# State-space convolution and a gated LoRA layer: B and its bias loaded later, warm-up products in three places

**Profile.** The page is one execution under the profiler, slowest core; times in us unless marked ns, Lnnn a source line. Parts: engine busy times, 40 slices in busy tenths (PEclk is TensorE's granted clock), DMA queues, the critical chain, the costliest instruction groups (busy, mean ns, idle before and its releaser), DMA issues.

```text
span 339.4 us, 8175 instructions
## 1 busy us (share of the span) xinstructions
PE 310.1 (91%) x2908; PEld 233.9 (69%) x2908; DVE 215.2 (63%) x763; ACT 158.8 (47%) x321; POOL 3.7 (1%) x20
## 2 busy tenths in 40 slices
PE   0147998979999999999999999999999999999996
PEld 0024975846868696868777786869686877868664
DVE  7985679886666758576666666674867465433232
ACT  3996498468254444628272644445372422201000
POOL 4000000000000000000000000000000000000000
PEclk9999999997999999999999999999999999999999
DMA  7937956156845757382918375574829192813011
GB/s 261 412 110 242 323 171 253 41 179 230 281 164 184 260 171 273 112 317 85 324 71 277 143 237 204 183 258 143 299 86 350 67 297 94 308 67 124 2 62 62
DMA packets 33201, 65.58 MB, mean 193 GB/s; under 512 B 7386, under 2 KB 9562, under 8 KB 33180
## 3 DMA queue, kind: packets, MB, share of 16 engines
q1 hardware_dynamic: 33180, 65.30, 55.7%
HBM read 55.81 MB, written 8.68 MB: 190 GB/s over the span
## 4 chain that ended last, share of the span: by engine, by line
PE 79%; DVE 13%; DMA 4%; issue 2%; ACT 2%; DVEq 0%; SPq 0%
PE lin L576 48%; PE conv L553 26%; PE lin L597 4%; DVE w_lo L683 2%; DMA toep<-kernels 2%; DMA kernels<-k_parts 1%; ACT w_hi L432 1%; DVE y_lo L1004 1%; PE k_sums L526 1%; DVE y L683 1%; DMA rate<-rates 1%; DVE res L683 1%; PE z_turned L586 1%; DVE ex_p L683 1%; DVE sm_n L683 0%
## 5 line engine op out<-in xcount | busy, mean ns | idle before, releaser
L576 PE MATMUL lin<-w_hi,y_hi 128*128 128x364 f16 x384 | 122.6, 319 | 0.1
L576 PE MATMUL lin<-w_hi,y_lo 128*128 128x364 f16 x384 | 122.4, 319 | 0.0
L576 PE MATMUL lin<-w_lo,y_hi 128*128 128x364 f16 x384 | 122.2, 318 | 0.0
L553 PE MATMUL conv<-x_hi,toep 128*128 128x256 f16 (+7 forms) x1024 | 103.9, 229 | 3.2 <-DMA toep<-kernels 2.2
L553 PE MATMUL conv<-x_lo,toep 128*128 128x256 f16 (+7 forms) x512 | 96.4, 228 | 0.0
L553 PEld LDWEIGHTS conv<-x_hi,toep 128*128 128x128 f16 x1024 | 80.3, 99 | 8.5 <-DVE x_lo L867 4.4
L576 PEld LDWEIGHTS lin<-w_hi,y_lo 128*128 128x128 f16 x384 | 37.4, 97 | 22.4 <-issue 0.3
L683 DVE SCALAR_TENSOR_TENSOR y<-conv,y_scale,mask 128x256 f32<-128x256 f32 x64 | 28.0, 479 | 38.9 <-PE conv L553 38.8
L438 ACT ACTIVATE y_hi<-y 128x1024 f16<-128x1024 f32 x16 | 16.9, 1056 | 76.3 <-DVE y L683 76.3
L576 PEld LDWEIGHTS lin<-w_hi,y_hi 128*128 128x128 f16 x384 | 37.5, 98 | 20.8 <-issue 0.5
L576 PEld LDWEIGHTS lin<-w_lo,y_hi 128*128 128x128 f16 x384 | 37.6, 98 | 20.4 <-issue 0.3
(11 more groups left out here) (158 smaller groups left out, 270.8 us busy)
## 6 DMA issues: line engine op xcount, KB each, us to landing
toep<-kernels SPq DMA_DIRECT2D x32, 1024.0 KB, 8.0
xc<-x_cols SPq DMA_DIRECT2D x16, 512.0 KB, 3.8
res<-x_rows SPq DMA_DIRECT2D x16, 512.0 KB, 9.5
out<-res SPq DMA_DIRECT2D x15, 512.0 KB, 2.8
w_raw<-weights SPq DMA_DIRECT2D x4, 1092.0 KB, 8.4
kernels<-k_parts SPq DMA_DIRECT2D x64, 4.0 KB, 1.4
swapped<-wave SPq DMA_DIRECT2D x24, 32.0 KB, 2.4
b_raw<-lora_b SPq DMA_DIRECT2D x1, 512.0 KB, 15.1
```

What stands on the lines that cost most here:

```text
L553: mm = pe.matmul(conv[h // 2][:, h % 2, d:BLOCKS], toep[:, u, h, part, d * P:(d + 1) * P], x[:, u, h, 0:n], start=(d == 0 and part == 0 an ...
L576: mm = pe.matmul(lin[c][:, 0:CH], first[:, u, k], second[:, k, c * CH:(c + 1) * CH], start=(k == 0 and first is y_hi and second is w_hi), ...
```

**Timings so far.**

| what | value |
|---|---|
| time, median of 3 runs (lowest to highest) | 338.01 us (337.02 to 340.16) |
| profiled execution: its time, its span | 341.2 us, 339.4 us |
| busy: PE, DVE, ACT | 310.1 us (91%), 215.2 us (63%), 158.8 us (47%) |
| gate_bias issued at, us to landing | 7.37 us, 13.0 |
| b_raw issued at, us to landing | 7.89 us, 15.1 |
| first warm-up: start, length, products | 23.14 us, 1.89 us, 4 |
| second warm-up: start, length, products | 25.20 us, 2.72 us, 6 |
| DVE sum of w_squares | 31.08 us |
| ACT b_hi from b_raw | 53.04 us |

**Computes.**

```python
def _get_kernel(log_dt, C, log_A_real, A_imag, length):
    Cc = C[..., 0] + 1j * C[..., 1]
    dt = jnp.exp(log_dt)
    A = -jnp.exp(log_A_real) + 1j * A_imag
    dtA = A * dt[:, None]
    P = dtA[:, :, None] * jnp.arange(length, dtype=jnp.float32)
    Cs = Cc * (jnp.exp(dtA) - 1.0) / A
    return 2.0 * jnp.einsum('hn,hnl->hl', Cs, jnp.exp(P)).real

def cond(u, length, log_dt, C, log_A_real, A_imag, D):      # u: (32, 64, 1024)
    mask = (jnp.arange(1024) < length[:, None]).astype(u.dtype)
    u_m = u * mask[:, None, :]
    kernel = _get_kernel(log_dt, C, log_A_real, A_imag, 1024)
    y = causal_convolution(u_m, kernel)                     # by FFT, first 1024 of 2048
    return (y + u_m * D[:, None]) * mask[:, None, :]

def ffn(h, W, b, A, B, gate_w, gate_b):                     # ranks 8, 16, 32, 64
    out = jnp.einsum('bsd,od->bso', h, W) + b
    x = h.reshape(-1, 1024)
    probs = jax.nn.softmax(x @ gate_w.T + gate_b, axis=-1)
    weights, selected = jax.lax.top_k(probs, 1)
    weights = weights / jnp.sum(weights, axis=-1, keepdims=True)
    lora = jnp.stack([x @ A[:r].T @ B[:, :r].T for r in RANKS], axis=1)
    return out + pick(lora, selected) * weights

out = x + ffn(cond(x, itok, ...), W, b, A, B, gate_w, gate_b)
```

**Change tried.** B (`b_raw`) and the tensor with B and the bias (`bias_raw`, three transfers) are issued behind the stores and Toeplitz rows of tiles 0 and 1, and ahead of x of tile 2; the gate's bias keeps its place. The warm-up has 13 products instead of 10: 4 after the first `sum_reach`, 4 after the second `sum_waves`, 5 ahead of the first convolution.

```diff
--- before.py
+++ after.py
@@ -29,7 +29,7 @@
 CH = COLS // 3
 Z0 = LENGTH - 2 * CH
 KROW = P + LENGTH
-WARM_UP = (4, 6)
+WARM_UP = (4, 4, 5)
 APART = 4
 HALF = RMAX
 LAST = 96
@@ -318,16 +318,16 @@
             load_x(1, 1)
             sp.dma_start(len_i[:], lengths.partition_broadcast(P)).then_inc(len_in, 16)
             sp.dma_start(gate_bias[:], gate_b.partition_broadcast(P)).then_inc(gate_in, 16)
+            sp.wait_ge(pad_out, 16)
+            store_kernels(0)
+            load_toep(0, 0)
+            store_kernels(1)
+            load_toep(1, 1)
             sp.dma_start(b_raw[:], lora_b).then_inc(b_in, 16)
             sp.wait_ge(bias_zeroed, 1)
             sp.dma_start(bias_raw[0:HALF], lora_b[0:HALF]).then_inc(bias_in, 16)
             for row in (HALF, LAST):
                 sp.dma_start(bias_raw[row:row + 1], bias.partition_broadcast(1)).then_inc(bias_in, 16)
-            sp.wait_ge(pad_out, 16)
-            store_kernels(0)
-            load_toep(0, 0)
-            store_kernels(1)
-            load_toep(1, 1)
             load_x(2, 0)
             load_x(3, 1)
             store_kernels(2)
@@ -641,12 +641,13 @@
             pe.matmul(k_bound_sum, ones[:], k_sizes[:], start=True, stop=True).then_inc(bound_done, 1)
             sum_waves(0, 0)
             sum_reach(0)
+            warm_up(WARM_UP[0])
             swap_waves(1, 1)
             sum_waves(1, 1)
-            warm_up(WARM_UP[0])
+            warm_up(WARM_UP[1])
             sum_reach(1)
             sum_squares(1, 1)
-            warm_up(WARM_UP[1])
+            warm_up(WARM_UP[2])
             convolve(0, 0)
             convolve(1, 1)
             first_linear()
```

**Outcome.** Run time went down by 0.86%.

| | before | after |
|---|---|---|
| median (17 runs each) | 340.07 us | 336.79 us |
| lowest to highest | 337.02 to 342.15 us | 334.70 to 338.26 us |
| profiled execution: time, span | 341.2 us, 339.4 us | 336.6 us, 334.8 us |

The ratio is 0.9914, 95% interval 0.989 to 0.9937: 0.9% faster, or 3.3 us between the medians. The three runs known at the time of the prediction had a median of 338.01 us; with 17 runs the kernel before stands at 340.07.

What follows compares the result with a forecast made beforehand. One chain was taken to carry the start: kernel rows stored, Toeplitz rows, first convolution, sum of the weights, w_scale. Gains 2.5 + 1.5 - 0.4 = 3.6 us gave 334.4 us, range 332.4 to 336.6.

Steps and rivals of the forecast that it cites:

- The queue term: At the kernel's start: with B and bias behind, tile 0's Toeplitz rows land near 27.5 us, saving 2.5 us.
- The clock term: First 48 products of the first convolution: TensorE's clock rises earlier, saving 1.5 of the 2.9 us at stake.
- The limit by the second tile's rows: Second convolution's start: its rows, queued near 30 us, land near 36.5, taking some 0.4 us of the largest gains.
- Behind that TensorE is full, and the gain stays.: Behind TensorE's 1.01 us wait for x_lo of tile 2, TensorE is full, so the gain at the start stays.
- The way to a loss that the prediction named: x of tile 2 comes later than x_lo needs it: gain lost, 1 us more, 339 us; chance of slower 0.03.

**Why the prediction was right in direction and wrong in level.**

The main cause of the gain: in the kernel before, B and its bias (768 KB) were issued ahead of the small stores of the kernel rows, which are read back as Toeplitz rows for the convolutions, and these stores landed only when B's bytes were through, 3.9 to 4.9 us after their issue. With B behind them they land in 1.4 to 1.5 us, and the Toeplitz rows of tile 0 are issued 3.4 us earlier (23.86 to 20.47). The stores of tile 1 stand behind tile 0's rows, so the same 3.4 us pass on to the rows of tile 1 (32.92 to 29.56). The loads moved alone gave ratio 0.989 (0.9857 to 0.9923), the whole change 0.9914 (0.989 to 0.9937); the warm-up changed alone gave 1.0007 (0.9974 to 1.0041); and with the loads moved and no warm-up product at all it was 0.988 (0.9841 to 0.992). The change is the move of the loads; the thirteen warm-up products bring nothing that the time shows.

Which steps failed: the forecast of 334.4 us was 2.4 us too low. Of this, 2.1 us are its base, 338.01 us, which stands at 340.07 with 17 runs; the gain, put at 3.6 us, was 3.3. That the gain came so close is partly luck: the gain by the clock was put at 1.5 us and was 2.6, the loss by the second tile's rows was put at 0.4 us and was 1.4, and the two errors nearly cancel.

Point by point:

- The queue term. The prediction gave 2.5 us for the earlier rows of tile 0. They were issued 3.4 us earlier, and the first convolution started 2.8 us earlier (30.11 to 27.29). The difference is the warm-up, which was said to stand in idle time and cost nothing: without any warm-up product the first convolution started at 26.77. Near in size, but the warm-up costs 0.5 us there.
- The clock term. TensorE ran the first 48 products of the first convolution at the lower level of its clock; the prediction counted 1.5 of the 2.9 us that they could save with the clock rising earlier. In the profiled execution they saved 2.6 us (5.8 to 3.1 us long), with TensorE going from the warm-up into the convolution without idling, where it had idled 2.19 us. Too small, and more important, put on the wrong path: it reaches w_scale (the scale of W) and the splits of W made with it (5.55 us earlier in all), but not the start of the third convolution, behind which TensorE is full. Without any warm-up the splits start 1.1 us later than in the changed kernel and the third convolution starts at 54.38 instead of 54.30.
- The limit by the second tile's rows. The second convolution can't start before they land; the prediction named this and gave it 0.4 us; it cost 1.4 (5.55 us gained at the splits of W, 4.15 at the third convolution). This is the step that failed in the mechanism. The estimate looked only at the start of the second convolution. Its second half needs the second pair of rows, and that pair lands 9.8 us after its issue, at 39.81 us, not 6 us after as the first pair does. The trace of the kernel before shows it already: there the second pair took 9.4 us. This chain, not w_scale, sets the end of the start phase after the change. Two kernels show it. With no warm-up product w_scale comes 1.1 us later and the third convolution does not. And where tile 0 keeps its early start and only the stores and rows of tile 1 stand behind B, the splits of W start 4.9 us earlier than before the change, the third convolution 0.5 us, and the ratio is 1.0016 (0.9988 to 1.0043), no gain. In this second kernel 1.6 us of the loss are a fall of TensorE's clock behind its wait of 3.98 us for the rows.
- How the 4.15 us come together. With the loads left as they were and the last warm-up group of six products lengthened to eleven, the 48 products took 3.1 us and w_scale came 2.7 us earlier, but the third convolution only 1.57 us (ratio 0.9955, 0.9935 to 0.9976); beyond that the rows of tile 1 hold it. The remaining 2.58 us come from issuing those rows 3.4 us earlier: the first linear layer starts at 42.92 us and not at 45.51, and the third convolution follows it by 11.4 us in both.
- "Behind that TensorE is full, and the gain stays." Right: 4.15 us at the third convolution, 4.6 us at the end of the profiled span (339.4 to 334.8), 3.3 us between the medians of 17 runs.
- The way to a loss that the prediction named, x of tile 2 coming too late, did not happen: ScalarE waited 0.93 us for it in the changed kernel, TensorE did not. Held back further, until the rows of tile 1 had landed, it did cost time: TensorE waited 1.45 us, and the ratio was 0.997 (0.9941 to 1.0). B landed at 41.8 us, not near 39, and was first read at 48.5.
- The level. The forecast and its range, up to 336.6 us, took as the base the median of three runs that spread over 3.1 us. From 340.07 us the same gain of 3.6 us gives 336.5, and 336.79 was measured. The range was drawn too tightly around a base that was not known to 2 us, and the chance of "faster by over 1%" was put at 0.54 for what came out as 0.9%.

Why single runs spread: in all eight kernels TensorE waits once, for 1.96 us, for the opened ranks of tile 1 (at 71.7 us in the changed one, 76.6 in the kernel before). In the six profiled executions with a mean granted clock below 1.000 the clock falls behind that wait, in the two with 1.000 it does not. The windows behind it, in the changed kernel and in the one without warm-up (window, its length, busy us of PE, PEld, DVE, ACT and POOL, the granted clock, the share and the rate of the transfers):

```profile
72.00:75.00 3.00, 3.00 (x12) 1.48 (x10) 2.53 (x9) 2.75 (x6) 0.00 (x0) 0.50 1.03 397
```
```profile
72.00:75.00 3.00, 2.92 (x19) 1.91 (x20) 2.80 (x10) 2.51 (x5) 0.00 (x0) 1.00 1.05 403
```

At a granted clock of 0.50, the lower level (1.2 GHz), TensorE got 12 products into 3 us, at 1.00 it got 19. Over a whole run the changed kernel took 334.70 to 335.02 us in the four runs with a mean granted clock of 1.000, and 336.22 us and more in the thirteen below that. The kernel with the warm-up alone, whose start is that of the kernel before, took 337.39 to 337.80 us at 1.000 and 340.3 us or more below; the kernel before itself took 336.28 to 337.81 in its seven runs at 1.000 beside the experiments. So the difference is 2.5 to 2.8 us between the runs at 1.000 and about 4 between the others, and the ratio is a mixture of the two. The Trainium skill (TensorE: Matmul & The Clock Gate, Part 1) says that the number of products at the lower clock at a kernel's start varies from run to run of one kernel. The runs here agree in so far as the mean granted clock of the changed kernel varies from 0.990 to 1.000 over 17 runs; the fall that the traces show stands at 72 us and not at the start. Why the distance is smaller in the runs at 1.000 was not tried and stays open. It may be that in these runs of the kernel before the first convolution ran at the higher level too, so that the change had less to save; no trace of such a run was kept. What speaks for it: with the last warm-up group lengthened to eleven products, where that convolution did run at the higher level, the runs at 1.000 (336.64 to 337.83 us) and the others (338.48 to 339.64) lie only 1.5 us apart between their medians, not 3.2 as with the warm-up alone.

**What to carry to other kernels.**

A small store at the head of a dependency chain should not be queued behind bulk loads that are needed much later: 768 KB ahead of stores of 4 KB cost 3.4 us, and the next tile's stores and rows, queued behind, inherited the delay. When one chain is shortened by several microseconds, follow the second longest chain to its last piece (here the second pair of rows, not the first) before counting the gain, with the durations that the trace of the kernel before gives (9.4 us for that pair). And before a range is drawn, ask how well the base is known: three runs spread over 3 us do not fix it to 1 us.

**What the runs showed of the hardware.**

- The second of two 1 MB reads of Toeplitz rows, issued 0.5 us after the first, landed 9.3 us after its issue with nothing issued behind it and 9.8 us with B and x behind it; the first took 6.1 us. So the two together needed about 10 us for 2 MB there. The kernel before had 9.4 us for the same pair, and the two kernels in which TensorE waited longest for these rows had 8.2 and 8.3. What sets this, and why the transfers of the kernel with nothing behind the rows ran at 160 and 224 GB/s in the first 4 us (from 30 us on) and at 357 in the next 2, was not tried.
- Idle times of TensorE of 1.46, 1.73 and 2.37 us left the products behind them at the higher level; behind 3.98 us the granted clock was 0.57, and behind the wait of 1.96 us it fell in six profiled executions and stayed at 1.00 in two. So the length of an idle time alone does not tell whether the level falls.
- In the kernel before, the products from 30.11 to 36 us ran at half rate while the granted-clock column of those windows read 1.00. There the level has to be read off the durations: 48 products in 5.92 us, then 24 in 1.52. The windows, with the granted clock as the third number from the end and the matmuls in the first brackets:

```profile
34.00:36.00 2.00, 2.00 (x21) 1.92 (x19) 0.00 (x0) 0.00 (x0) 0.00 (x0) 1.00 0.94 191
36.00:38.00 2.00, 2.00 (x30) 1.94 (x30) 1.37 (x4) 0.00 (x0) 0.00 (x0) 1.00 1.00 266
```
